# Graph layer kernel: product laid out with a block's inputs side by side, VectorE's residual and reciprocals and POOL's table read moved within the step

### What is the reference?

```python
def rgcn_layer(x, src, dst, edge_type, W, root, bias):
    xj = x[src]
    out = x @ root + bias
    for r in range(R):                       # a scan in the original
        mask = (edge_type == r)
        s = segment_sum(xj * mask[:, None], dst)
        cnt = segment_sum(mask, dst)
        hb = (s / maximum(cnt, 1.0)[:, None]).reshape(N, 64, 4)
        out = out + einsum('nbi,bio->nbo', hb, W[r]).reshape(N, d)
    return out

h = relu(layernorm(x))                       # no affine part, eps 1e-5
h = relu(rgcn_layer(h, ..., W1, root1, bias1))
return x + rgcn_layer(h, ..., W2, root2, bias2)
```

### What does the change do?

The expanded weights, and with them the product, are stored in the order block, output, input instead of input, block, output. POOL's `half` adds inputs 0 and 1 of each group of four neighbours to inputs 2 and 3, and `msg` adds the two neighbours that are left. On VectorE the residual goes from ahead of `carry` and `masks` to the end of the step, and the reciprocals (`node_root`, `edge_root`) go behind `o1_low_part`. On POOL the table read of layer two goes behind the message of the first tile.

```diff
@@ weights in the setup
-  pdo(G.tensor_copy(w_r[:, :].rearrange("p (i b o) -> p i b o", o=DB, i=DB),
-                   whole[:, :].rearrange("p (b i o) -> p i b o", o=DB, i=DB)))
+  pdo(G.tensor_copy(w_r[:, :].rearrange("p (b o i) -> p b o i", o=DB, i=DB),
+                   whole[:, :].rearrange("p (b i o) -> p b o i", o=DB, i=DB)))
@@ tiles
-  half = sb("half", [P, W // 2])
+  half = sb("half", [P, D, 2])
@@ POOL, message
+  four = prod[:, u, :].rearrange("p (n i) -> p n i", i=DB)
   waits(pool, "pool", (prod_done, 2 * e + u + 1), (msg_ready, 2 * e + u))
-  G.tensor_tensor(half[:, :], prod[:, u, 0:2 * D], prod[:, u, 2 * D:4 * D], op=ALU.add).then_inc(half_ready, 1)
+  G.tensor_tensor(half[:, :, :], four[:, :, 0:2], four[:, :, 2:4], op=ALU.add).then_inc(half_ready, 1)
   waits(pool, "pool", (half_ready, 2 * e + u + 1), (agg_done, 2 * e + u - 3))
-  G.tensor_tensor(msg[:, er % 2, u, :], half[:, 0:D], half[:, D:2 * D], op=ALU.add).then_inc(msg_ready, 1)
+  G.tensor_tensor(msg[:, er % 2, u, :].unsqueeze(2), half[:, :, 0:1], half[:, :, 1:2], op=ALU.add).then_inc(msg_ready, 1)
@@ POOL, step
+  message(e, er, 0)
   if layer == 2 and next_pair(g, 2):
       read_table(e + 2, er + 2)
-  message(e, er, 0)
@@ DVE, product
-  h = h_scaled[:, u, :].rearrange("p (b i) -> p i b", i=DB)
+  h = h_scaled[:, u, :].rearrange("p (b i) -> p b i", i=DB)
   waits(dve, "dve", (wexp_done, 2 * e + u + 1), (h_ready, e + 1), (half_ready, 2 * e + u - 1))
-  V.tensor_tensor(prod[:, u, :].rearrange("p (i b o) -> p i b o", o=DB, i=DB),
-                  psum[3][:, :].rearrange("p (i b o) -> p i b o", o=DB, i=DB),
-                  h.unsqueeze(3).broadcast_to([P, DB, B, DB]), op=ALU.mult).then_inc(prod_done, 1)
+  V.tensor_tensor(prod[:, u, :].rearrange("p (b o i) -> p b o i", o=DB, i=DB),
+                  psum[3][:, :].rearrange("p (b o i) -> p b o i", o=DB, i=DB),
+                  h.unsqueeze(2).broadcast_to([P, B, DB, DB]), op=ALU.mult).then_inc(prod_done, 1)
@@ DVE, step
+  if has_nodes(g):
+      o1_low_part(g)
   if not known(g) or g + 2 < GROUPS:
       node_root(g + 2)
   if layer == 1 and next_pair(g, 1):
       edge_root(e + 1)
-  if has_nodes(g):
-      o1_low_part(g)
   if not known(g) or g + 1 < GROUPS:
       hT_low_part(g + 1)
   if has_pair(g):
       product(e, 1)
-  if has_nodes(g):
-      waits(dve, "dve", (mm2_done, g + 1))
-      x_g = x_sb[:, r, :, :].rearrange("p q d -> p (q d)")
-      V.tensor_tensor(x_g, psum[2][:, :], x_g, op=ALU.add).then_inc(res_ready, 1)
   if known(g) and g == PAIRS:
       carry(PAIRS - 1, PAIRS - 1, 1)
   elif first_sums(g):
       carry(e - 1, er - 1, 1)
   if has_pair(g):
       masks(e, er)
+  if has_nodes(g):
+      waits(dve, "dve", (mm2_done, g + 1))
+      x_g = x_sb[:, r, :, :].rearrange("p q d -> p (q d)")
+      V.tensor_tensor(x_g, psum[2][:, :], x_g, op=ALU.add).then_inc(res_ready, 1)
```

### Where does the old version spend its time?

One profiled execution on the slowest core, in us unless ns is written; L12 is line 12 of the kernel. 1 busy time (PEld: TensorE's weight loads), 2 busy tenths in 40 slices (PEclk: granted clock), 3 DMA queues, 4 the chain that ended last, 5 costly groups with the idle time before them and its releaser, 6 DMA issues. The chain is left out here.

```text
span 3042.4 us, 68061 instructions
## 1 busy us (share of the span) xinstructions
PE 2661.7 (87%) x15844; PEld 2058.5 (68%) x16089; DVE 2262.7 (74%) x3605; ACT 1683.1 (55%) x3431; POOL 2203.1 (72%) x2209
## 2 busy tenths in 40 slices
PE   0199999999999999997999999989998968888886
PEld 0177777777777777775666666666666648888886
DVE  6677777777777777775888788878887856666665
ACT  0166666666666666664555555545555536666664
POOL 7366666666666666665888888888888868888886
PEclk9999999999999999998999999999999979999999
DMA  0344444444444444444666566655555545555553
GB/s 20 101 147 150 148 148 148 148 152 151 148 149 150 151 151 151 151 145 130 175 172 176 167 172 172 172 167 170 171 169 171 171 126 185 186 188 186 188 186 129
DMA packets 333159, 474.54 MB, mean 156 GB/s; under 512 B 72742, under 2 KB 263569, under 8 KB 332714
## 3 DMA queue, kind: packets, MB, share of 16 engines
q1 hardware_dynamic: 264114, 374.12, 37.0%
q0 software_dynamic: 68992, 99.82, 13.6%
HBM read 265.45 MB, written 209.94 MB: 156 GB/s over the span
## 5 line engine op out<-in xcount | busy, mean ns | idle before, releaser
L715 POOL TENSOR_TENSOR half<-prod 128x512 f32<-128x512 f32 x392 | 503.7, 1285 | 299.3 <-DVE prod L814 274.7
L814 DVE TENSOR_TENSOR prod<-banks,h_scaled 128x1024 f32<-128x1024 f32 x392 | 477.6, 1218 | 258.1 <-PE banks L1045 171.5
L912 ACT ACTIVATE hn<-x_sb,nnmr,nrstd 128x256 f32<-128x256 f32 x784 | 406.7, 598 | 0.8 <-DVE nnmr L801 0.8
L939 ACT ACTIVATE sums<-banks 128x256 f32<-128x256 f32 x392 | 148.7, 379 | 397.7 <-DVE msg L823 389.8
L718 POOL TENSOR_TENSOR msg<-half 128x256 f32<-128x256 f32 x392 | 287.6, 734 | 98.3 <-POOL half L715 95.1
L748 POOL DMA_INDIRECT h1in<-sum,idx_sum x196 | 305.7, 1560 | 54.4 <-issue 49.3
L1064 PE MATMUL banks<-msg,same_dst 128*128 128x256 f32 x784 | 255.3, 407 | 82.9 <-DVE same_dst L831 72.7
L846 DVE SCALAR_TENSOR_TENSOR o1T_lo<-banks,o1T_hi 128x1024 fp32r<-128x1024 f32 x196 | 240.0, 1224 | 96.5 <-ACT o1T_hi L931 96.5
L1025 PE MATMUL banks<-hT_hi,root_hi 128*128 128x512 f32 x784 | 284.0, 443 | 1.1 <-DVE hT_lo L838 1.1
L786 DVE BATCH_NORM_STATS2 nbn<-x_sb 128x6 f32<-128x512 f32 x392 | 259.9, 704 | 19.4 <-DMA x_sb<-in_x 13.5
L724 POOL DMA_INDIRECT xe<-in_x,ecol x196 | 192.0, 979 | 102.3 <-issue 61.5
(11 more groups left out here) (172 smaller groups left out, 6186.4 us busy)
## 6 DMA issues: line engine op xcount, KB each, us to landing
x_sb<-in_x SPq DMA_DIRECT2D x196, 512.0 KB
out<-x_sb SPq DMA_DIRECT2D x196, 512.0 KB
sum<-sums SPq DMA_DIRECT2D x196, 256.0 KB
p_src<-psrc_out SPq DMA_DIRECT2D x98, 256.0 KB
h1in<-p_src SPq DMA_DIRECT2D x98, 256.0 KB
s1d<-sum SPq DMA_DIRECT2D x98, 256.0 KB, 2.9
s2d<-sum SPq DMA_DIRECT2D x98, 256.0 KB
etab<-edge_table SPq DMA_DIRECT2D x196, 32.0 KB
```

Of the source, the lines that this page charges most:

```text
L715: G.tensor_tensor(half[:, :], prod[:, u, 0:2 * D], prod[:, u, 2 * D:4 * D], op=ALU.add).then_inc(half_ready, 1)
L814: V.tensor_tensor(prod[:, u, :].rearrange("p (i b o) -> p i b o", o=DB, i=DB), psum[3][:, :].rearrange("p (i b o) -> p i b o", o=DB, i=DB) ...
L912: last = A(hn[:, q, :], x_sb[:, r % 4, q, :], ACT.Relu, scale=nrstd[:, q:q + 1], bias=nnmr[:, q:q + 1])
```

### How fast was the old version?

| what | before |
|---|---|
| time, median of 3 runs | 3046.86 us (3045.44 to 3048.88) |
| the profiled execution: its time, its span | 3044.13 us, 3042.4 us |
| TensorE (PE) busy | 2661.7 us, 87% |
| VectorE (DVE) busy | 2262.7 us, 74% |
| ScalarE (ACT) busy | 1683.1 us, 55% |
| POOL busy | 2203.1 us, 72% |
| half, POOL, 392 times | 503.7 us, mean 1285 ns |
| msg, POOL, 392 times | 287.6 us, mean 734 ns |
| product, DVE, 392 times | 477.6 us, mean 1218 ns |

### Did it help?

The edit cost 3.5% of the run time.

The changed kernel took 3151.83 us (median; 3150.91 to 3157.05), the kernel before 3046.15 us beside it. The ratio is 1.035 with a 95% interval of 1.0334 to 1.0367: 106 us slower. The forecast was 3160 us, between 3085 and 3240.

What follows compares the result with a forecast made beforehand. Layer one was taken as bound by TensorE, layer two by POOL. Late normalisation adds 98 x 1.2 = 118 us in layer one, layer two about the same, third stage untouched: 3160 us, between 3085 and 3240.

Steps and rivals of the forecast that it cites:

- The reciprocals now wait behind an operation that cannot start sooner: Layer one, VectorE: reciprocal and scaling wait behind the low part, which began at 703.25; nnmr ready about 705.0, was 702.2.
- ScalarE starts to normalise 1.27 us later, and nothing shortens the chain to TensorE; 1.2 us a step: Layer one: normalising begins about 705.15 instead of 703.88, with hardly any slack before TensorE's product with hTe; 118 us.
- The term, the first term: Layer one: the later normalisation costs 1.2 us a step over 98 steps, 118 us.
- hT_lo is about 0.9 us late as well, and TensorE waits for it: Layer one: hT_lo comes about 0.9 us later, and TensorE waits for it before the transposes; no separate cost given.
- Moving the table read leaves POOL's total the same, so it costs nothing in layer two: Layer two, POOL: the read moves behind the first sum and POOL's total stays the same, 11.0 us per step.
- The residual fits into idle time: Layer one, VectorE: the residual put last fits into its idle time; no cost given.
- POOL's sums take about the same: Layer two, POOL: sums with pairs and steps of two elements likely run at about the same speed.
- The rate of the prediction: Layer two, POOL: each 0.1 us on both sums would be 0.4 us per step, 39 us.
- The other side: Faster, chance 0.12: normalisation delay absorbed, faster sums take layer two from 11.0 to 9.95 us per step, 98 us less: 2950.
- the second: Layer two: no change counted, as POOL binds at 11.0 us per step and its sums stay about the same.

### Why was the prediction right?

The main cause of the 106 us is the place of the reciprocals. Moved back in front of the low part of layer one, and nothing else, they brought the changed kernel from 3151.8 to 3060.1 us; put behind it in the kernel before, and nothing else, they made its layer one as long as in the changed kernel (1309.5 and 1309.6 us for 97 steps, against 1218.9).

- **The reciprocals now wait behind an operation that cannot start sooner.** Right. Before, VectorE ran them while ScalarE was still making o1T_hi, the input of the low part, and then waited 0.46 us more; after, it idles 1.54 us for o1T_hi and does them behind the low part. They were free where they stood.
- **ScalarE starts to normalise 1.27 us later, and nothing shortens the chain to TensorE; 1.2 us a step.** Right in kind, about 0.2 us too large. ScalarE normalises nodes, then edges, then copies `hTe`, in order, and TensorE needs `hTe` for the last product of the step. Counted from the step's first product, ScalarE started 1.06 us later and TensorE's product 0.95 us later, and the step grew from 12.57 to 13.50 us. I laid the recorded durations end to end; in the trace VectorE's next operation begins about 0.1 us before the record of the one ahead of it ends, and the low part itself came 0.08 us sooner after the first product. The term was 118 us and measured 91.
- **hT_lo is about 0.9 us late as well, and TensorE waits for it.** It did, 0.49 us a step, but this is not what sets the step. In the step shown the transposes behind that wait were done 0.46 us before ScalarE came to copy `hTe`. With the reciprocals put behind hT_lo too, that wait was gone, TensorE waited 1.96 us a step for `hTe`, and the step was 15.35 us.
- **Moving the table read leaves POOL's total the same, so it costs nothing in layer two.** The total did stay, the time did not: with the new layout and the late read the kernel took 16 us more than with the layout alone. POOL's gather then waits for the indices (45.9 us between 1700 and 2400), and VectorE's nnmr meets POOL's sums more often; which of the two costs the time is open.
- **The residual fits into idle time.** The prediction says it of layer one, and there it holds: without the late reciprocals its length is that of before (1217.4 us). In layer two, for which the prediction gives the move no cost, it cost 33 us over the layout alone. How, no run here isolates. The store of the nodes waits for the residual and stands in SyncE's list ahead of loads that layer two needs, which is a reading of the code; with the residual last POOL waited six times, up to 5.4 us, for such a load (`ecol`) between 1700 and 2400, and with the layout alone never longer than 0.3 us. That is from a profiled execution 30 us over the median, in which the granted clock over 1500 to 2400 us was 0.97, against 1.00.
- **POOL's sums take about the same.** Wrong, and in the good direction. Neighbouring inputs brought half from 1.285 to 1.045 us and msg from 0.734 to 0.613 us, and the layout alone made the kernel 25 us faster (3020.8 us, in a kernel that left its weights in the old order and so summed other values). The rate of the prediction, 39 us for each 0.1 us on both, would have given 71 us for these 0.24 and 0.12 us; beyond the first 0.24 us a step other waits bound layer two. The other side, layer two falling to TensorE's busy 9.95 us a step, was therefore far off; from 11.0 it would be 103 us, not the 98 us stated.
- **The sum.** Layer one gave +91 us (forecast 118). Layer two gave +12 us (forecast 0), the net of the faster sums and of the moves that cost. That 3160 came within 10 us of 3151.8 is partly luck: the first term was too large, the second missing, and with 118 us on 3046.9 the sum is 3165, of which the prediction made 3160.

What stays open: with the layout of before, late reciprocals cost layer two about 68 us by the medians, but nothing with the rest of the change in place (1146.8 us with them late, 1149.6 with them in front), and put later still, behind hT_lo, only 27 us (1162.2 against 1134.7). The operation that meets POOL's sums is one way in which the moves act on each other: with the reciprocals in front and both other moves it lost about 80 us between 1400 and 2500, with the whole change 3 us. That it sets the time is not shown.

The Trainium skill, GPSIMD Engine Reference, section "Performance pitfalls for Q7 kernels", gives a penalty for reads of SBUF whose step is above 8 bytes. The inner step of msg is now 8 bytes, and it took 0.613 us against 0.734 with contiguous inputs: this trace agrees that there is no penalty at 8 bytes. The changed setup copy of the weights reads with a step of 16 bytes; it took 1.98 us where the copy of before, which reads runs of four neighbouring words, took 1.04, which agrees with a penalty above 8.

### What carries over to other kernels?

Before moving short operations behind a long one, look at what the long one waits for. If that wait is longer than the short ones, they are free in front. Behind, their result comes later by the long one's whole time as well (here 2.6 us later after the step's first product), and what goes beyond the slack of the engine that needs it is lost (here ScalarE felt 1.06 us of it). Then follow the result through that engine's list in order to the engine that binds the stage; a copy two places further down may be what it waits for. And a saving on the binding engine is worth only the distance to the next bound: here 0.7 us a step of POOL's time was worth 0.24 us. Last, compare the durations of small operations before and after a move: one of 0.16 us took up to 2.3 us where it met a sum of POOL.

### What did the runs show of the hardware?

POOL's addition of two f32 inputs was faster when the inputs lay side by side: 1.285 to 1.045 us for 512 results a partition, 0.734 to 0.613 us for 256. That is an estimate of 2.15 and 1.69 ns for each further result ((1285 - 734) / 256 and (1045 - 613) / 256), the second with two different patterns of inputs taken as alike. A 128x1024 f32 copy by POOL in the setup took 1.04 us with a read of runs of four neighbouring words and 1.98 us with a read of every fourth word:

```profile
21.99 1.98 POOL L286 COPY w_r<-w_f 128x1024 f32<-128x1024 f32 x1 [15.31 <-DMA bias_col<-in_L_gnn_bias]
```

VectorE's operation on two small SBUF inputs (nnmr, 128x4) took 0.16 us alone. Where it met a sum of POOL it ended with the sum: 214 of 214 cases in layer two, within 0.06 us. The low part o1T_lo, which reads PSUM, kept its 1.22 us where POOL's next sum began beside it (1998.71 and 1998.90, in the changed kernel with the reciprocals in front).

Some half sums of the changed kernel show 1.62 us. Their records begin before that of the gather ahead of them ends, and the time past its end is close to the usual 1.05 us; two rows of the timeline of the kernel after:

```profile
2110.91 1.55 POOL L749 DMA_INDIRECT h1in<-sum,idx_sum  x1 [0.30 <-issue]
...
2111.92 1.62 POOL L716 TENSOR_TENSOR half<-prod 128x512 f32<-128x512 f32 x1
```

The gather ends at 2112.46 and the sum at 2113.54, 1.08 us later. The profile's mean of 1183 ns for `half` is raised by this; in layer one, where it does not occur, the mean is 1037 ns.
